# Attention's mask loop, its projections and preparation reordered, and layer 1's first norms computed at the end of the stage before

**Trace summary.** The page is one execution under the profiler, slowest core; times in us unless marked ns, Lnnn a source line. Parts: engine busy times, 40 slices in busy tenths (PEclk is TensorE's granted clock), DMA queues, the critical chain, the costliest instruction groups (busy, mean ns, idle before and its releaser), DMA issues. The chain is left out here.

```text
span 1368.7 us, 20434 instructions
## 1 busy us (share of the span) xinstructions
PE 956.2 (70%) x5710; PEld 726.9 (53%) x5712; DVE 828.6 (61%) x2522; ACT 612.5 (45%) x1277; POOL 503.9 (37%) x596
## 2 busy tenths in 40 slices
PE   1884766767623998999887437587635999999900
PEld 0631555555422877777776214344424877777700
DVE  4479668888867454733576379997837521007344
ACT  1342156666554422333332366777536645555500
POOL 0003023333212666662774377100000664036164
PEclk9998555555655899999999768888875999999955
DMA  6940000000050112554553211000011123223131
GB/s 179 289 126 1 0 0 0 0 0 0 0 219 16 47 43 91 161 166 143 157 154 110 65 48 47 8 1 1 1 68 74 45 90 97 57 72 90 40 85 46
DMA packets 130723, 96.99 MB, mean 71 GB/s; under 512 B 11600, under 2 KB 121552, under 8 KB 129616
## 3 DMA queue, kind: packets, MB, share of 16 engines
q1 hardware_dynamic: 118352, 70.79, 17.7%
q0 software_dynamic: 12288, 25.19, 6.2%
HBM read 45.61 MB, written 50.33 MB: 70 GB/s over the span
## 5 line engine op out<-in xcount | busy, mean ns | idle before, releaser
L1036 POOL DMA_INDIRECT e_xs<-h_tok,rows_of x128 | 130.0, 1015 | 106.1 <-DMA e_xs<-h_tok,rows_of 36.5
L1627 DVE COPY e_y_rows<-e_ps_y 128x512 f32<-128x512 f32 x68 | 46.9, 690 | 176.4 <-PE e_ps_y L1232 133.0
L700 ACT ACTIVATE mask<-ps_q,k_neg 128x256 bf16<-128x256 f32 x256 | 100.6, 486 | 24.1 <-PE ps_q L793 24.1
L1049 POOL DMA_INDIRECT e_got<-e_ys,e_rows_of x64 | 65.8, 1028 | 107.3 <-DMA e_ys<-e_y_rows 89.0
L793 PE MATMUL ps_q<-q_parts,pick 128*128 (+1 forms) x256 | 70.9, 423 | 41.7 <-DVE mask L621 38.7
L1184 PE MATMUL e_ps_gu<-e_w_all,e_x_turned 128*128 x384 | 98.0, 399 | 2.0 <-ACT e_x_turned L1354 1.7
L621 DVE TENSOR_TENSOR mask<-ps_q,k_tok 128x1024 bf16<-128x1024 f32 x64 | 75.3, 1218 | 28.3 <-PE ps_q L793 26.4
L1360 ACT ACTIVATE e_silu<-e_ps_gu 128x512 f32<-128x512 f32 x48 | 28.8, 600 | 135.6 <-PE e_ps_gu L1184 135.6
L1036 POOL DMA_INDIRECT e_xs<-h_tok,e_rows_of x64 | 63.8, 997 | 67.5 <-DVEq L1488 34.8
L1365 ACT ACTIVATE e_hidden<-e_ps_up 128x512 f32<-128x512 f32 x80 | 47.8, 597 | 85.9 <-PE e_ps_up L1214 85.9
L2048 POOL DMA_INDIRECT c_got<-e_ys,rows_of x64 | 69.8, 1090 | 42.3 <-POOLq L118 23.1
(11 more groups left out here) (373 smaller groups left out, 2375.5 us busy)
## 6 DMA issues: line engine op xcount, KB each, us to landing
e_x_rows<-e_xs SPq DMA_DIRECT2D x68, 256.0 KB, 3.3
e_ys<-e_y_rows SPq DMA_DIRECT2D x68, 256.0 KB, 2.4
e_xs<-zeros SPq DMA_DIRECT2D x2, 6144.0 KB, 34.2
e_w_all<-in_w SPq DMA_DIRECT2D x4, 1536.0 KB, 12.8
e_xs<-zeros SPq DMA_DIRECT2D x2, 2560.0 KB, 27.2
e_w_all<-in_w SPq DMA_DIRECT2D x4, 1024.0 KB, 10.5
e_xs<-h_tok,rows_of POOLq DMA_INDIRECT x128, 2.3
result<-x_tok SPq DMA_DIRECT2D x8, 256.0 KB
```

The lines of the kernel that those rows point to most:

```text
L700: last = nc.scalar.activation(mask[u][QS // 2 + j][keys][:, h * T:(h + 1) * T], psq[1][:, h * T:(h + 1) * T], ACT.Sign, bias=k_neg[u][:, k ...
L1036: nc.gpsimd.indirect_dma_start(out=xs[part], out_offset=bass.IndirectOffsetOnAxis(ap=rows_of[:, t * K + k:t * K + k + 1], axis=0), in_=til ...
L1049: nc.gpsimd.indirect_dma_start(out=got[t % GB][:, k * P:(k + 1) * P], out_offset=None, in_=ys[part], in_offset=bass.IndirectOffsetOnAxis(a ...
```

**Timings so far.**

- median of three runs: 1368.47 us (1367.03 to 1370.48)
- the profiled execution, its span: 1370.42 us, 1368.7 us
- busy over the span: PE 956.2 us (70%), DVE 828.6 us (61%), ACT 612.5 us (45%), POOL 503.9 us (37%)
- attention's mask compare, DVE L621: 64 x 1218 ns
- attention's sums of parts, DVE L633: 64 x 596 ns
- spread, PE L793: 256 x 423 ns
- products, PE L819 and L810: 1024 x 215 ns, 64 x 558 ns (overlapping)
- signs, ACT L700: 256 x 486 ns
- one batch of the mask loop, end of sums to end of sums: 250.16 to 261.67 us (11.5 us)

**Computes.**

```python
def _L0_attn_ref(h, Wq, bq, Wk, bk, Wv, bv, W1, b1, W2, b2):      # 16 heads of 8
    q, k, v = heads(h @ Wq + bq), heads(h @ Wk + bk), heads(h @ Wv + bv)
    proj = lambda x4: gelu(x4.reshape(B, T, H * D) @ W1 + b1) @ W2 + b2     # one number per head
    q_proj, k_proj = proj(q), proj(k)
    std = sqrt(0.5 * (var(q_proj, axis=1) + var(k_proj, axis=1)) + 1e-6)
    q_proj = (q_proj - mean(q_proj, axis=1)) / std
    k_proj = (k_proj - mean(k_proj, axis=1)) / std
    vc = v - mean(v, axis=2)
    # keys and queries are sorted together; cumulative sums give, for each query,
    # sum over keys below it of vc * (q - k), and the sum of |q - k|
    return 2.0 * context / maximum(norm, 1e-4)
...
x = x + _layernorm(_L0_attn_ref(_layernorm(x), ...))
x = x + _layernorm(_L0_ffn_ref(_layernorm(x), ...))     # 32 experts, top 4, a shared expert
x = x + _layernorm(_L1_attn_ref(_layernorm(x), ...))    # RWKV: time mix, then channel mix
x = x + _layernorm(_L1_ffn_ref(_layernorm(x), ...))     # 8 experts, top 2, a shared expert
```

**Patch.** The value projection's bias and the copy of its transposed rows go from VectorE to ScalarE, whose loop over groups is written out. The zeros of `q_parts` and the constant `pick` are made by ScalarE at the start of attention in place of GpSimd at the start of the preparation. The preparation has two buffers of `qn`, `kn` and `hi_r`; its copies go to ScalarE, its subtraction to GpSimd, and the sum of keys is formed once for all batches. In the mask loop TensorE does products 2 and 3 together, then spreads 1 and 3; VectorE takes the sums of the batch before between its two masks. In the RWKV block's last steps the first half's norm of the output, the addition and the statistics of the sum are computed, and the first two groups' rows normalised; the second mixture starts from these, norms the second half later, and shifts its second half's turns and rankings.

```diff
+        q_parts = sb("q_parts", N, F32R)
+        pick = sb("pick", HEADS * P, F32R)
...
+                    for rows, first in ((slice(0, HR), 0), (slice(HR, PR), HR), (slice(PR, P), 0)):
+                        nc.scalar.activation(pick[rows, :].rearrange("p (h t) -> p h t", t=P),
+                                             ident[rows, first:first + HEADS].unsqueeze(2).broadcast_to(
+                                                 [rows.stop - rows.start, HEADS, P]), ACT.Copy).then_inc(pick_made, 1)
+                    nc.scalar.activation(q_parts[PR:P, :].rearrange("p (t c) -> p t c", c=P),
+                                         env["zeros"][PR:P, :].unsqueeze(1).broadcast_to([P - PR, TILES, P]),
+                                         ACT.Copy).then_inc(rows_cleared, 1)
...
-                    with act.Fori(0, GROUPS) as g:
+                    for g in range(GROUPS):
+                        act.wait_ge(v_ps, FROM + g + 1)
+                        if g:
+                            act.wait_ge(centred, FROM + g)
+                        nc.scalar.activation(v_fm[:, :], ps[2][:, :], ACT.Identity,
+                                             bias=b["bv"][:, :]).then_inc(v_sb, 1)
                         for x in "qk":
                             act.wait_ge(up_ps[x], FROM + g + 1)
                             act.wait_ge(pr_ps[x], FROM + g)
                             nc.scalar.activation(gelu[x][:, :], up[x][:, :], ACT.Gelu,
                                                  bias=b["b1"][:, :]).then_inc(up_sb[x], 1)
+                        act.wait_ge(vt_ps, FROM + g + 1)
+                        nc.scalar.activation(v_tok[:, g * GW:(g + 1) * GW], ps[7][:, :], ACT.Copy).then_inc(vt_sb, 1)
...
-                        dve.wait_ge(v_ps, FROM + g + 1)
-                        nc.vector.tensor_scalar(v_fm[:, :], ps[2][:, :], b["bv"][:, :], None,
-                                                ALU.add).then_inc(v_sb, 1)
...
-                        if not is_at(g, GROUPS):
-                            dve.wait_ge(vt_ps, FROM + g + 1)
-                            nc.vector.tensor_copy(at(v_tok, g * GW, GW), ps[7][:, :]).then_inc(vt_sb, 1)
...
-                        nc.vector.tensor_copy(q_parts[0:HR, bass.ds(b_ * T, T)], qn[0:HR, :])
-                        c.link(nc.vector.tensor_copy(hi_r[HR:PR, :], qn[HR:PR, :]))
-                        c.link(nc.vector.tensor_tensor(q_parts[HR:PR, bass.ds(b_ * T, T)], qn[HR:PR, :],
-                                                       hi_r[HR:PR, :].bitcast(F32), ALU.subtract))
...
+                    with dve.Fori(0, NB // 2) as b2_:
+                        for u in range(2):
+                            b_ = b2_ * 2 + u
+                            dve.wait_ge(qk_ps, FROM + b2_ * 2 + u + 1)
+                            dve.wait_ge(parted, FROM + b2_ * 2 + u + 1)
+                            nc.vector.tensor_scalar(qn[u][0:PR, :], at(proj["q"], b_ * T, T), at(pmean["q"], b_, 1),
+                                                    at(rs, b_, 1), ALU.subtract, ALU.mult)
+                            nc.vector.tensor_scalar(kn[u][0:PR, :], at(proj["k"], b_ * T, T), at(pmean["k"], b_, 1),
+                                                    at(rs, b_, 1), ALU.subtract, ALU.mult).then_inc(qk_rows, 1)
...
+                        if now:
+                            masks(b_, parity, 0)
+                        if before:
+                            sums_in(b_ - 1)
+                        if now:
+                            masks(b_, parity, 1)
+                        if before:
                             results(b_ - 1)
...
-                        act.wait_ge(ksum_ps, FROM + b_ + 1)
-                        nc.scalar.activation(at(k_sum, b_ * HEADS, HEADS), pso[1][:, 0:HEADS],
-                                             ACT.Copy).then_inc(ksum_sb, 1)
...
+                            act.wait_ge(qk_rows, FROM + b2_ * 2 + u + 1)
+                            nc.scalar.activation(q_parts[0:HR, bass.ds(b_ * T, T)], qn[u][0:HR, :], ACT.Copy)
+                            act.wait_ge(parted, FROM + b2_ * 2 + u + 1)
+                            nc.scalar.activation(hi_r[u][HR:PR, :], qn[u][HR:PR, :], ACT.Copy).then_inc(high_out, 1)
...
+                    act.wait_ge(ksum_ps, FROM + 1)
+                    nc.scalar.activation(k_sum[:, :], pso[1][:, 0:NB * HEADS], ACT.Copy).then_inc(ksum_sb, 1)
...
-                    nc.gpsimd.memset(qn[PR:P, :], 0.0).then_inc(rows_cleared, 1)
-                    nc.gpsimd.memset(kn[PR:P, :], 0.0).then_inc(rows_cleared, 1)
-                    nc.gpsimd.memset(q_parts[PR:P, :].bitcast(F32), 0.0).then_inc(rows_cleared, 1)
...
-                    nc.gpsimd.memset(pick[:, :].bitcast(F32), 0.0).then_inc(pick_made, 1)
...
+                    with pool.Fori(0, NB // 2) as b2_:
+                        for u in range(2):
+                            pool.wait_ge(high_out, FROM + b2_ * 2 + u + 1)
+                            nc.gpsimd.tensor_tensor(q_parts[HR:PR, bass.ds(b2_ * (2 * T) + u * T, T)], qn[u][HR:PR, :],
+                                                    hi_r[u][HR:PR, :].bitcast(F32), ALU.subtract).then_inc(parted, 1)
...
+                    with pe.Fori(0, NB // 2) as b2_:
+                        for u in range(2):
+                            pe.wait_ge(qk_rows, FROM + b2_ * 2 + u + 1)
+                            pe.wait_ge(qk_sb, FROM + b2_ * 2 + u + 1)
+                            for x, src in enumerate((qn[u], kn[u])):
+                                for t in range(TPB):
+                                    o = (x * TPB + t) * P
+                                    last = nc.tensor.transpose(pso[2 * u][:, o:o + P], src[:, t * P:(t + 1) * P],
+                                                               ident[:, :])
+                            last.then_inc(qk_ps, 1)
...
                             mask_values(b_ - 1, 1 - parity, 2)
+                            mask_values(b_ - 1, 1 - parity, 3)
                         if now:
                             spread_q(b_, 1)
-                        if before:
-                            mask_values(b_ - 1, 1 - parity, 3)
-                        if now:
                             spread_q(b_, 3)
...
+                if gated:
+                    for g in range(GPP + 2):
+                        norm_y(g)
+                    norm_x(0)
+                else:
+                    norm_x(2)
                 for g in range(GPP):
-                    if g + 1 < GPP:
+                    if g + 1 < GPP and g + 1 > NORMED:
                         norm_x(g + 1)
                     turned(g)
                 if gated:
...
+                    norm_y(GPP)
+                    norm_y(GPP + 1)
                     exps(0)
-                    for g in range(GPP + 2, GROUPS):
-                        norm_y(g)
                     for n in range(SU):
                         shared(n)
+                        if n < 2:
...
+                def front_root(st, mean_, var, tmp_, shift_, done, cols):
+                    yield from env["merge_steps"](ce, st, mean_, var, tmp_, P // 2)
+                    ce.mark(nc.vector.tensor_scalar(tmp_, var, 1.0 / P, LN_EPS, ALU.mult, ALU.add))
+                    yield
+                    ce.wait()
+                    yield from env["inverse_root_steps"](ce, var, tmp_, root_tmp[:, cols])
+                    nc.vector.scalar_tensor_tensor(shift_, mean_, -1.0, var, ALU.mult, ALU.mult).then_inc(done, 1)
+
+                def front_y():
+                    dve.wait_ge(stats_done, FROM + PT)
+                    yield from front_root(stats[:, 0:PT * 6], mean[:, 0:PT], scale_y1[:, 0:PT], spread[:, 0:PT],
...
+                def front_added(*which):
+                    for g in which:
+                        dve.wait_ge(front_normed, FROM + g + 1)
+                        nc.vector.tensor_tensor(group(x_tok, g), group(x_tok, g), group(y_tok, g),
+                                                ALU.add).then_inc(front_sums, 1)
+                        yield
+                        dve.wait_ge(front_sums, FROM + g + 1)
+                        for t in range(g * TPG, (g + 1) * TPG):
+                            cs.mark(nc.vector.bn_stats(stats[:, t * 6:t * 6 + 6], x_tok[:, t * P:(t + 1) * P]))
+                            yield
...
+                             front_y() if n == GROUPS - 1 else iter(()))
                     if n >= 3:
                         product(n - 3)
+                    if n == GROUPS + 1:
+                        together(front_added(0, 1))
...
+                             front_x(0) if n == GROUPS + 1 else iter(()), front_added(2, 3) if n == GROUPS + 1 else iter(()))
+                    if n == GROUPS + 1:
+                        together(front_x(1))
...
+                def front_norm_x(g):
+                    act.wait_ge(front_ready, FROM + g // 2 + 1)
+                    for t in range(TPG):
```

(117 more changed lines are left out.)

101 lines of the change are left out of this document (49 added, 52 removed).

**Forecast.** Attention was taken as bound by VectorE and chains through it, the second mixture by TensorE once it has rows. Five terms (9, 7, 14, 8, 11 us) sum to 49 us, giving 1320 us, range 1303 to 1338.

**Effect.** New time over old: 0.9568, so faster.

The kernel after takes 1308.66 us (median of eight runs, 1303.53 to 1310.33) against 1366.86 us: a ratio of 0.9568, with a 95% interval of 0.955 to 0.9585, or 58 us less.

A forecast was written before the change was run, and what follows sets the result against it.

The forecast's parts named there:

- Projections: Attention's value projection: two operations leave VectorE, TensorE's work limits a group to about 5 us; eight groups give about 9 us.
- Merging of statistics: Attention's merging of statistics: most constant writing moves from GpSimd to ScalarE's idle start, so it loses about 7 us.
- Preparation: Attention's 16 preparation batches: two buffers and four engines bring 2.6 us each to about 1.6; about 14 us gained.
- Mask loop: Attention's mask loop: a longer run of matmuls raises the clock a little, a batch takes 11.0 us; 8 us gained.
- 11.9 us for a clock that does not rise: Mask loop batch at half clock: 7.4 us of TensorE plus sums and second masks; 6 us lost without any rise.
- the forecast's condition of a rising clock: Mask loop: the longer run of matmuls raises the clock a little; 15 us gained at a high clock.
- Second mixture: Layer 1: half the norms move into VectorE's idle time in the last RWKV steps; 11 us of TensorE's 25.1 us wait.
- The slower case: Mask loop sums wait for all products, batch 14.5 us; early norms only lengthen the RWKV block; near 1386 us, chance 0.03 slower.

**Why the prediction was right, and where its terms were off.**

The kernel became 58 us faster (1366.86 to 1308.66 us); 49 us less and 1320 us were forecast. Every term had the right sign; three came out larger than forecast, the projections a little smaller and the preparation as forecast. The main cause is not one edit but three of similar size, each of which ended a wait on the path that sets the end: TensorE's wait for the first normalised rows of the second mixture (its stretch 350.3 to 331.4 us, less about 2 us by which the RWKV block grew), VectorE's wait for a spread in the mask loop (195.3 to 180.7 us), and the one-batch-at-a-time chain of the preparation (45.1 to 30.9 us). Put back one at a time, the late norms (with the earlier turns and rankings) cost 16 us, the old loop order 17 us and a single preparation buffer 18 us. The projections and the merging of the statistics gave about 8 us each in the traces.

- **Projections: 9 us forecast, 7.7 measured.** A group fell from 6.16 to 5.03 us once two operations had left VectorE, and TensorE's own work was to limit it. It does: from 75 to 100 us TensorE is busy 23.86 of 25 us, VectorE 20.54. ScalarE's table load, which stood in each of the eight passes of its loop at 1283 ns, is there once in the written-out loop; how much of the gain is due to that and how much to VectorE no run tells apart. The Trainium skill, page "ScalarE: Activation LUTs", section "What ACT_TABLE_LOAD costs", gives the same 1283 ns for the load.
- **Merging of statistics: 7 us forecast, 8.2 measured.** The step was that GpSimd's writes of zeros and of the selection matrix hold up VectorE's small operations. It is shown: with these writes back on GpSimd, operations of 0.17 us take 1.7 to 2.94 us and end when GpSimd's do, and the first normalised scalars come 8.0 us later (130.00 against 122.00 us). The whole kernel took 5 us longer, an amount that its noise leaves unsure. ScalarE makes the constants from 16.0 to 25.3 us, where its first other work begins at 29.7 us, so they cost nothing there.
- **Preparation: 14 us forecast, 14.2 measured.** The forecast named two buffers and four engines together. It is the overlap: with one buffer and the same engines a batch takes 2.93 us, against 2.6 before the change and about 1.6 after it. Whether the overlap would do as much with all the work on VectorE no run shows.
- **Mask loop: 8 us forecast, 14.7 measured.** The mechanism was right: the sums fill the time in which VectorE waited for the spread. The term was a batch brought from 11.5 to 11.0 us, sixteen times. The 11.0 us came true (11.02 us in the mean). The batch before was mis-sized: 11.5 us is the shorter of two that alternate, and the mean was 11.97. With that mean the same forecast would have been about 15 us (an estimate: 16 times 0.95 us).
- **That 11.0 us came out so well is luck in part.** It stood between 10.6 us, put down as VectorE's own work, and 11.9 us for a clock that does not rise, and both were off. VectorE's own batch is 11.0 us: its operations in the loop took 165.9 us where they took 159.0 before, 0.43 us more a batch, as some now run beside GpSimd's and take longer. The 11.9 us came from TensorE's chain from the end of the masks to the last product, put at 7.4 us at half clock (the lower level, 1.2 GHz) against 6.1 us of VectorE's work, so that the sums would wait. In a batch that ran at the lower level (0.50) until 209.2 us, midway through its last product, the chain took 6.65 us: the durations had been added up, but a group of matmuls starts about 0.2 us before the one ahead of it has ended. VectorE's results and first masks took 6.8 us in that batch. The products are therefore ready in time, though barely: had the last product taken 1.66 us like the first, in place of 1.54, the chain would have been 6.77 us (an estimate). The batch is VectorE's own, and the forecast's condition of a rising clock was not needed.
- **A higher clock alone does not give the loop's gain.** The granted clock of the mask loop did rise, from 0.57 to 0.76 in the stretches of 50 us looked at and from 0.60 to 0.74 over the whole loop. But with VectorE's new order and TensorE's old one the clock was 0.77, and the loop took 195.1 us, as long as before the change at 0.57, because product 3 stood behind a spread that waits for the first masks and the sums waited 1.25 us for it in a typical batch. With both orders put back in the kernel after it took 200.3 us, with both new 180.7; the two orders changed alone in the kernel before shortened its loop by 16.2 us. Moving the sums ahead of the second masks gives 5 us by itself; the rest needs all products ahead of that mask's spread as well. What the products' order gives by itself was not run.
- **Second mixture: 11 us forecast, 18.8 measured in its own stretch, about 16 in all.** The forecast took something off for a delay of the RWKV block by the early norms. There is one, but it is small: the block takes 248.0 us in the mean of three traces without early norms and 250.2 in the mean of five with them. TensorE's wait for its first rows fell from 25.1 to 7.7 us, of which all that is left is the change of stage, and that 17.4 us came through to the end, since TensorE is busy almost without a gap further on. With the norms made late again, and the turns and rankings early, the wait was 24.8 us, the stretch 350.3 us and the whole kernel 16 us longer. What was mis-sized is how much of the wait comes back: nearly all of it.
- **The slower case did not come.** It had TensorE wait for the second masks with no product left to do. TensorE does idle there, 2.96 us in a typical batch, but its remaining work fits under VectorE's.

By the medians the terms were too small by 9 us in all, less than their differences from the traces suggest: the trace after is of one of the quickest executions. The 2.5 us by which the stretch between attention and the second mixture is shorter in it are scatter: five kernels with the same code there take 637.1 to 642.6 us.

**What to carry to other kernels.**

When two engines hand work to each other in a loop, write down for one batch which engine's queue is full and put every operation of the other so that its result is ready when that queue reaches it; an order changed on one engine alone may give little: here the loop took 200.3 us with both orders old, 195.1 us with one changed and 180.7 us with both. Take the length of a batch from the mean of several, for batches can alternate (here 12.4 and 11.5 us). Sum a chain of matmul groups from start to start and not from durations, or overlapping work is counted twice. Moving operations to idle engines lengthens the chain of one batch, so give it a second buffer, and move the first norms of a stage into the idle end of the stage before if the engine that bounds the next stage waits for them; look at what that costs the stage before (about 2 us here, for a wait shorter by 17.4).

**What the runs showed of the hardware.**

- GpSimd's large writes hold VectorE's small `tensor_scalar` operations until they end (0.17 us became up to 3.35 us), while a small operation with two inputs took 0.17 us beside such a write. One with two inputs took 1.91 us beside GpSimd's select. GpSimd's subtractions in the new preparation do the same on a small scale: `kn` took 0.94 us in place of 0.40 us where one of them (0.71 us) ran beside it.
- The granted clock of the mask loop changed with the order of the queues, in stretches of 50 us: 0.57 to 0.60 with both old orders, 0.76 to 0.84 with both new ones, and 0.77 with VectorE's new order alone. What in the order sets it stays open. Four spreads take 1.20 to 1.22 us at the lower level of 1.2 GHz and 0.71 to 0.74 us at the upper one of 2.4 GHz. The time of the loop did not follow the clock: 195.3 us at 0.57 and 195.1 us at 0.77.
- A loop of the hardware loaded ScalarE's table in each pass where the function had not been used ahead of it: 8 loads of 1283 ns in the 8 passes with Gelu, and, at the start of attention, 4 in the 4 passes that copy `h_fm`. In the kernel after, this latter loop is unchanged, but ScalarE copies the constants ahead of it, and it holds no load: there is one at 14.71 us, ahead of the constants, and the loop's copies follow without. The Gelu loop, written out, loads once; whether a Gelu ahead of it would have done the same was not run. One row from the kernel before, then two from the kernel after:

```profile
29.84 1.28 ACT L467 ACT_TABLE_LOAD   x1 [29.84 <-PE ps L287]
```

```profile
14.71 1.28 ACT L469 ACT_TABLE_LOAD   x1 [14.71 <-PEq L294]
...
29.72 0.60 ACT L478 ACTIVATE h_fm<-ps 128x512 f32 x1 [4.44 <-PE ps L288]
```
